# Output projections of two chunks accumulated in one PSUM group, and matmuls without a reader ahead of TensorE's waits

## Chip, cores and metric

One Trainium2 chip, eight cores, one launch. A batch row is worked on by two cores (cores 0 and 1 take row 0, and so on); both do all the layers for the row's 512 tokens, and each gives one half of them (256) in the last stage. The metric is the device time in microseconds of the slowest of the eight cores. The executable program is the same on all of them; which half a core gives is an input.

## What is computed

The input `x` is 4 x 512 x 512. The reference, cut to its three stages (each is added to the running `x`):

```
x = x + attn_stack(layernorm(x))      # 2 layers: retention + FFN (512 -> 2048 -> 512, gelu)
x = x + quant_mlp(layernorm(x))       # int8 "smooth quantised" MLP, weights per batch row
x = x + moe_ffn(layernorm(x))         # shared SwiGLU (2048 wide) + routed SwiGLU (256 wide)

def smooth_quant_linear(x, w):        # x [T, D], w [O, D]
    s   = sqrt(max|x| over T / max|w| over O)
    xs, ws = x / s, w * s
    x_scale, w_scale = row maxima of |xs|, |ws| / 127
    x_q, w_q = clip(round(xs / x_scale)), clip(round(ws / w_scale))
    return x_q @ w_q.T * x_scale * w_scale.T
quant_mlp: h = smooth_quant_linear(x, w[512, 512]); a = silu(h[:, :256]) * h[:, 256:]
           smooth_quant_linear(a, ctx[512, 256])
```

In both layers of the first stage the head-wise part and the FFN end in an output projection whose result is added to the residual: `ret = (...) @ Wo + x` and `x = gelu(...) @ W2 + b2 + ret`.

## The kernel before, in words

Every product of the first and third stage is made of numbers split in two fp32r parts, high and low; `split_product` (L192 to L197) issues three matmuls for one product (high x high L195, high x low L196, low x high L197). ScalarE or GpSimd round the high parts, VectorE and GpSimd form the low parts (`low`, L1006; `round_high`, L1492; `split_in_rest`/`split_in` on GpSimd, L1515).

The work is cut into **chunks** (4 per attention or FFN stage: 2 heads, or 512 hidden columns) and **halves** of 256 tokens. One **item** is a chunk and a half. A stage runs 8 items (NI) in the order of `ITEMS`: (chunk 0, half 0), (1, 0), (0, 1), (1, 1), (2, 0), (3, 0), (2, 1), (3, 1). So items 2j and 2j+1 always have the same half. Items are numbered n through both layers (16 of attention, 16 of FFN).

The **output projection** of an item goes to PSUM banks 6 and 7, one for each 128 tokens: `attn_out(n)` (L439 to L453) with one split product per bank, `ffn_out(m)` (L523 to L538) with four. It is issued by TensorE one or two items late. VectorE's `add_out` (L1110 to L1114) then adds each bank to the residual `X` and signals `a_added` or `f_added`. TensorE waits for that signal before it starts the next item's product in the same bank. The layer norms of the next stage wait for the adds of their half.

No planner orders the work. Each engine's queue is written out by hand, item by item, in one function per engine (`attn_item`, `ffn_item`, then `quant_first`, `quant_second`, the MLP), and the engines are tied by semaphores. An engine blocks at the first wait in its queue that is not met.

The **quantised stage** is a chain of small steps between the engines. For TensorE:

- `quant_turn(1)` (L587): after the last FFN product, transposes the normed rows of half 1 (L597), each 128 rows as VectorE delivers them (`norm_rows`, L1045). VectorE takes column maxima (L1289), makes the smoothing ratio; GpSimd takes the root (L1568) and scales the weights (L1586).
- `quant_first` (L607): 16 transposes of scaled x (L613) and 16 of the scaled weights (L620); VectorE's row maxima (L1326, L1330); ScalarE rounds (L932, L936); GpSimd and VectorE make integers (L1590, L1593, L1334, L1340); bf16 transposes (L630, L642), a row of scales (`scale_row`, L604) between them; VectorE clips out of PSUM (L1337, L1343); 16 bf16 matmuls of 128x512 (L650). VectorE's queue has an own sum (L1346) after the clips, then scales each result (L1352), and multiplies it with its silu (L1356).
- `quant_second` (L654): the same for the second linear, with less of everything (L660, L667, L673, L680, L604, L689, L696).
- `mlp_turn` (L700) transposes the normed rows for the last stage (L704), then the MLP starts with `mlp_head(0)` (48 matmuls of 256 columns), the router's 24 matmuls of 8 columns, and goes on with 9 chunks without a pause.

Most banks are free in the quantised stage at one time or another; bank 2 and bank 7 are those that the change uses.

Of the kernel before, what the change touches and what calls it, by code (L numbers as in the profile page):

```python
# [5 lines left out]
P = 128  # L6
# [7 lines left out]
HT = HALF // P  # L14
# [60 lines left out]
def decoder_kernel(nc, x, wa_attn, wb_attn, wa_ffn, wb_ffn, params, b2, consts, decay,  # L75
# [6 lines left out]
    with ExitStack() as ctx:  # L82
# [127 lines left out]
        def norm_number(kind, idx):  # L210
# [7 lines left out]
            return 4 + 4 * LAYERS + idx + (3 if kind == "m" else 0)  # L218

# [85 lines left out]
        def _(pe):  # L305
# [133 lines left out]
            def attn_out(n, part=range(HT)):  # L439
# [4 lines left out]
                for t in part:  # L444
# [4 lines left out]
                    if n:  # L449
                        pe.wait_ge(s["a_added"], HT * (n - 1) + t + 1)  # L450
                    cols = slice(t * P, (t + 1) * P)
                    split_product(pe, bank[6 + t][:, :], (gated[:, n % 2, 0, cols], gated[:, n % 2, 1, cols]),
                                  (WB[:, g % 2, 0, 0:DIM], WB[:, g % 2, 1, 0:DIM]), True, True).then_inc(s["a_out"], 1)  # L453

            def attn_item(l, i):
# [24 lines left out]
                if i == 1:  # L480
                    if l:
                        pe.wait_ge(s["f_added"], HT * l * NI)
                    ln_turn(2 * l, 1, ATTN_LN_BANKS)
# [39 lines left out]
            def ffn_out(m, part=range(HT)):  # L523
# [6 lines left out]
                for t in part:  # L530
                    if i == 0:
                        pe.wait_ge(s["a_added"], HT * ((l + 1) * NI - 1) + t + 1)
                    else:
                        pe.wait_ge(s["f_added"], HT * (m - 1) + t + 1)
                    for k in range(FT):
                        mm = split_product(pe, bank[6 + t][:, :], hl(H[:, m % 2], k, slice(t * P, (t + 1) * P)),
                                           (w[0][:, k, :], w[1][:, k, :]), k == 0, k == FT - 1)
# [48 lines left out]

            def quant_turn(h):  # L587
# [4 lines left out]
                if h:  # L592
                    pe.wait_ge(s["qn_max"], KT)
                for t in range(HT * h, HT * h + HT):
# [12 lines left out]
            def quant_first():  # L607

                pe.wait_ge(s["f_added"], HT * LAYERS * NI)
# [26 lines left out]

                pe.wait_ge(s["qw_round"], 2)
# [7 lines left out]

                pe.wait_ge(s["qx_clip"], 2)
# [7 lines left out]
            def quant_second():  # L654
                K = QI // P
                for t in range(TT):
                    pe.wait_ge(s["q_act"], t + 1)
# [5 lines left out]

                for k in range(K):
# [6 lines left out]
                for t in range(TT):  # L671
# [19 lines left out]
                mm.then_inc(s["qw_iturned"], 1)  # L691
                pe.wait_ge(s["qx_clip"], 3)
# [7 lines left out]
            def mlp_turn():  # L700
                for done, t in enumerate(M_ORDER):
# [58 lines left out]
            mlp_turn()  # L760
            pe.wait_ge(s["m_hi"], KT)
# [236 lines left out]
        def _(dve):  # L998
# [135 lines left out]
            def attn_item(l, i):  # L1134
# [14 lines left out]
                if i == NI - 1:  # L1149
                    add_out(n - 2, "a_out", "a_added")  # L1150
                    dve.wait_ge(s["a_added"], HT * (n - 1))
# [521 lines left out]
```

## Time and profile before

| | |
|---|---|
| median of 3 runs | 559.16 us (559.07 to 560.75) |
| the profiled execution | 559.55 us |
| span of its slowest core (6), first to last instruction | 557.8 us |
| spans of the eight cores | 550.2 to 557.8 us; after core 6 come core 3 with 554.6 and core 7 with 553.9 |
| TensorE busy | 492.4 us (88%), 3400 matmuls |
| VectorE busy | 391.8 us (70%) |
| GpSimd busy | 243.1 us (44%) |
| ScalarE busy | 205.7 us (37%) |

The page gives, for 40 equal slices of the span, the clock that TensorE was granted in tenths of full speed: 9 or more nearly everywhere, 8 and 7 at the turns between stages, and 5 to 8 in the slices from 418 to 488 us. Full speed is 2.4 GHz, and 0.50 means 1.2 GHz.

How to read it: all trace rows are of core 6, the slowest, unless a core is named. A timeline row gives start, duration from the first start to the last end of the merged instructions, engine, line, what is written and read, the shape, the count, and in brackets the time that the engine stood idle before it and the instruction that ended the idleness. The profiled execution's time less the span of its slowest core is 1.75 us, which lies around the span.

### The profile page before, as it was taken

What the parts mean: (1) busy time and instruction counts of PE and PEld (TensorE: products, weight loads), DVE (VectorE), ACT (ScalarE), POOL (GpSimd) and SP (SyncE); (2) the same over time, 40 slices, a digit from 0 to 9 for tenths busy, and PEclk for the clock granted to TensorE, in tenths of its full rate; (3) what the DMA queues carried; (4) which work ended last, traced back from release to release, by engine and by line L of the source; (5) the groups of instructions that cost most, each with busy time, mean ns of one, the idle gap of its engine ahead of it and who ended that gap; (6) DMA issues with size and microseconds to landing.
All of it is one profiled execution on the core that took longest, in us unless ns stands there. A gap on an engine that the chain in (4) does not pass through costs nothing.

```text
span 557.8 us, 8593 instructions; the slowest of 8 cores (550.2 to 557.8 us)
## 1 busy us (share of the span) xinstructions
PE 492.4 (88%) x3400; PEld 447.4 (80%) x3400; DVE 391.8 (70%) x598; ACT 205.7 (37%) x391; POOL 243.1 (44%) x181
## 2 busy tenths in 40 slices
PE   1689999877999999999998789999995665999997
PEld 1589999876899988989998688899975433999996
DVE  6778677858757276685778577588576885579893
ACT  1444544452423232445544434144211531243320
POOL 4533742734363273227527333642514601447651
PEclk9999999889999999999999789999996576899999
DMA  8503203403322020022042724212120100035521
GB/s 230 173 2 114 77 1 152 152 1 95 133 76 95 20 75 1 1 96 95 2 139 88 221 99 170 78 55 97 20 88 9 46 31 0 1 128 212 189 77 38
DMA packets 10343, 47.06 MB, mean 84 GB/s; under 512 B 1728, under 2 KB 2112, under 8 KB 5952
## 3 DMA queue, kind: packets, MB, share of 16 engines
q1 hardware_dynamic: 10016, 46.42, 23.6%
q8 instruction: 27, 0.44, 0.3%
q10 hardware_dynamic: 288, 0.09, 0.1%
q14 instruction: 12, 0.10, 0.1%
HBM read 45.99 MB, written 0.52 MB: 83 GB/s over the span
## 4 chain that ended last, share of the span: by engine, by line
PE 63%; DVE 14%; issue 11%; POOL 8%; ACT 4%; DMA 1%; POOLq 0%; DVEq 0%; ACTq 0%
PE bank L195 18%; PE bank L197 17%; PE bank L196 17%; DVE x_rows L1045 2%; POOL w_in L1515 2%; DVE stats L1032 2%; POOL ffn_hidden L1492 2%; PE bank L386 2%; PE bank L429 2%; POOL w_in L1492 1%; POOL rstd L1501 1%; DVE x_turned L1062 1%; POOL y_rstd L1496 1%; PE bank L413 1%; DVE x_turned L1006 1%
## 5 line engine op out<-in xcount | busy, mean ns | idle before, releaser
L195 PE MATMUL bank<-x_turned,w_in 128*128 128x256 f32 x528 | 155.2, 294 | 7.3 <-DVE x_turned L1006 6.3
L197 PE MATMUL bank<-x_turned,w_in 128*128 128x256 f32 x528 | 153.2, 290 | 0.0
L196 PE MATMUL bank<-x_turned,w_in 128*128 128x256 f32 x528 | 153.1, 290 | 0.0
L195 PEld LDWEIGHTS bank<-x_turned,w_in 128*128 128x128 f32 x528 | 105.2, 199 | 9.2 <-issue 6.7
L196 PEld LDWEIGHTS bank<-x_turned,w_in 128*128 128x128 f32 x528 | 105.3, 199 | 0.8
L197 PEld LDWEIGHTS bank<-x_turned,w_in 128*128 128x128 f32 x528 | 105.1, 199 | 0.0
L1492 POOL TENSOR_TENSOR ffn_hidden<-hidden,one 128x512 fp32r<-128x512 f32 x41 | 49.1, 1202 | 111.7 <-ACT hidden L900 71.8
L1006 DVE TENSOR_TENSOR ffn_hidden<-hidden,ffn_hidden 128x512 fp32r<-128x512 f32 x41 | 56.2, 1381 | 42.9 <-POOL ffn_hidden L1492 42.9
L1515 POOL TENSOR_TENSOR w_in<-raw_in,w_in 128x1024 fp32r<-128x1024 f32 x25 | 64.6, 2583 | 2.0
L195 PE MATMUL bank<-w_out,ffn_hidden 128*128 128x512 f32 x164 | 64.7, 394 | 0.0
L196 PE MATMUL bank<-w_out,ffn_hidden 128*128 128x512 f32 x164 | 64.1, 391 | 0.0
L197 PE MATMUL bank<-w_out,ffn_hidden 128*128 128x512 f32 x164 | 63.9, 390 | 0.0
L1114 DVE TENSOR_TENSOR resid<-resid,bank 128x512 f32<-128x512 f32 x64 | 43.2, 681 | 25.1 <-PE bank L197 25.1
L900 ACT ACTIVATE hidden<-bank,params 128x256 f32<-128x256 f32 x64 | 30.2, 474 | 72.9 <-PE bank L197 72.7
L1492 POOL TENSOR_TENSOR w_in<-raw_in,one 128x1024 fp32r<-128x1024 f32 x25 | 47.6, 1903 | 0.4 <-PE bank L197 0.4
L1006 DVE TENSOR_TENSOR w_in<-raw_in,w_in 128x1024 fp32r<-128x1024 f32 x23 | 44.8, 1947 | 1.2 <-ACT w_in L782 1.1
L195 PE MATMUL bank<-w_in,x_turned 128*128 128x256 f32 x128 | 38.4, 300 | 4.3 <-DVE x_turned L1006 4.1
L788 ACT ACTIVATE w_out<-raw_out 128x1024 fp32r<-128x1024 f32 (+2 forms) x25 | 30.0, 1201 | 31.6 <-PE bank L197 31.6
L1501 POOL TENSOR_TENSOR rstd<-var_eps,minus_half 128x2 f32<-128x2 f32 (+1 forms) x17 | 11.6, 685 | 58.4 <-DVE var_eps L1040 58.2
L196 PE MATMUL bank<-w_in,x_turned 128*128 128x256 f32 x128 | 36.9, 289 | 0.0
L197 PE MATMUL bank<-w_in,x_turned 128*128 128x256 f32 x128 | 36.9, 288 | 0.0
L1006 DVE TENSOR_TENSOR w_out<-raw_out,w_out 128x1024 fp32r<-128x1024 f32 (+2 forms) x27 | 36.5, 1351 | 0.1
(199 smaller groups left out, 937.8 us busy)
## 6 DMA issues: line engine op xcount, KB each, us to landing
raw_in<-wa_mlp_dram SPq DMA_DIRECT2D x9, 1024.0 KB, 6.1
raw_in<-wa_attn_dram SPq DMA_DIRECT2D x8, 1024.0 KB, 6.2
raw_in<-wa_ffn_dram SPq DMA_DIRECT2D x8, 1024.0 KB, 7.5
raw_out<-wb_ffn_dram SPq DMA_DIRECT2D x8, 1024.0 KB, 5.6
raw_out<-wb_mlp_dram SPq DMA_DIRECT2D x9, 512.0 KB, 3.2
raw_out<-wb_attn_dram SPq DMA_DIRECT2D x8, 256.0 KB, 3.4
quant_area_attn<-quant_w_dram SPq DMA_DIRECT2D x1, 1024.0 KB, 7.3
quant_area_attn<-x_rows_dram SPq DMA_DIRECT2D x1, 1024.0 KB, 12.4
```

Source lines behind the costliest of these rows:

```text
L195: pe.matmul(out_, wh, vh, start=start, stop=False)
L196: pe.matmul(out_, wh, vl, start=False, stop=False)
L197: return pe.matmul(out_, wl, vh, start=False, stop=stop)
L386: mm = pe.matmul(bank[2 + r][:, j * HALF:HALF + j * P], kT[rows, n % 2, kp, keys], qT[rows, n % 2, qp, rest], start=(kp, qp) == (0, 0), st ...
L429: mm = pe.matmul(bank[5][:, at_:at_ + HEAD], yT[:, r, t * P:(t + 1) * P], centre[:, :], start=True, stop=True)
L788: act.activation(WB[:, g % 2, 0, 0:n], rawB[:, g % 2, 0:n], ACT.Copy).then_inc(s["wb_hi"], 1)
L900: act.activation(hid[:, ft, :], bank[ft][:, 0:HALF], ACT.Gelu_apprx_tanh, bias=b1[:, l * CHUNKS + c, ft:ft + 1]).then_inc(s["f_gelu"], 1)
L1006: return dve.tensor_tensor(dst, full, f(hi), ALU.subtract)
L1114: dve.tensor_tensor(resid(h)[:, t, :], resid(h)[:, t, :], bank[6 + t][:, :], ALU.add).then_inc(s[added], 1)
L1492: return pool.tensor_tensor(hi, full, one[:, 0:1].to_broadcast([P, n]), ALU.mult)
L1501: pool.tensor_tensor(rstd[:, cols], ve[:, cols], mhalf[:, cols], ALU.pow).then_inc(s["norm_pow"], 1)
L1515: pool.tensor_tensor(WA[:, g % 2, 1, 0:WSPLIT], rawA[:, g % 2, 0:WSPLIT], f(WA[:, g % 2, 0, 0:WSPLIT]), ALU.subtract).then_inc(s["wa_lo_po ...
```

## The change

Two edits that don't touch each other.

**Pairs.** The product of an even item opens the PSUM group in banks 6 and 7 and leaves it open, and the product of the following odd item adds to it. `add_out` returns at once for an even item; for an odd one it adds the sum of both. The counts of `a_added` and `f_added` become those of pairs.

**Matmuls without a reader.** `keep_running(bank, n)` issues n bf16 matmuls of 128 x 512 with the identity as both operands, into a bank that holds nothing at that time. Eleven calls put 80 of them into TensorE's queue (one call is in a loop of four, with 2 each time).

```
+        def pairs_before(n):
+            return n // 2
 in attn_out(n):
-                    if n:
-                        pe.wait_ge(s["a_added"], HT * (n - 1) + t + 1)
+                    if n and n % 2 == 0:
+                        pe.wait_ge(s["a_added"], HT * (pairs_before(n) - 1) + t + 1)
...
-                                  (WB[:, g % 2, 0, 0:DIM], WB[:, g % 2, 1, 0:DIM]), True, True).then_inc(s["a_out"], 1)
+                                  (WB[:, g % 2, 0, 0:DIM], WB[:, g % 2, 1, 0:DIM]), n % 2 == 0, n % 2 == 1).then_inc(s["a_out"], 1)
 in ffn_out(m):
-                    else:
-                        pe.wait_ge(s["f_added"], HT * (m - 1) + t + 1)
+                    elif i % 2 == 0:
+                        pe.wait_ge(s["f_added"], HT * (pairs_before(m) - 1) + t + 1)
...
-                                           (w[0][:, k, :], w[1][:, k, :]), k == 0, k == FT - 1)
+                                           (w[0][:, k, :], w[1][:, k, :]), k == 0 and i % 2 == 0, k == FT - 1 and i % 2 == 1)
+            def keep_running(o, n):
+                for _ in range(n):
+                    pe.matmul(o[:, :].rearrange("p (a n) -> p a n", a=4), identb[:, :],
+                              identb[:, :].unsqueeze(1).to_broadcast([P, 4, P]), start=True, stop=True)
 in quant_turn(1), ahead of the transposes L597:
+                    pe.wait_ge(s["ident_copied"], 1)
+                    keep_running(bank[2], 8)
 in quant_first(), ahead of L613:
+                keep_running(bank[2], 12)
 ahead of L630:
-                pe.wait_ge(s["ident_copied"], 1)
                 pe.wait_ge(s["qx_round"], 2)
+                keep_running(bank[2], 3)
 ahead of L642, then ahead of L650:
                 scale_row(bank[6])
+                keep_running(bank[7], 3)
...
+                keep_running(bank[7], 5)
 in quant_second(), in the loop over t ahead of L660; ahead of L667; ahead of L680; ahead of L696:
+                    keep_running(bank[7], 2)
...
+                keep_running(bank[7], 10)
...
+                keep_running(bank[7], 4)
...
+                keep_running(bank[2], 4)
 in mlp_turn(), ahead of L704; then ahead of mlp_head(0):
+                keep_running(bank[2], 20)
...
+            keep_running(bank[2], 3)
 in add_out (VectorE):
+                if n % 2 == 0:
+                    return
```

The other waits for `a_added` and `f_added` (before the layer norms, the b2 add and the quantised stage) get the counts of pairs, and stay where they were.

## Rows read from the trace of the kernel before

**Rows 1.** Spans and granted clock of all cores, the slowest one.

```profile
core 6: 557.8 us, clock 0.945
```

**Rows 2.** Timeline of TensorE, end of the FFN and quantised stage.

```profile
406.43 1.06 PE L597 MATMUL bank<-ident,quant_area_attn 128*128 128x128 f32 x8 [0.95 <-DVE quant_area_attn L1045]
...
420.86 2.02 PE L597 MATMUL bank<-ident,quant_area_attn 128*128 128x128 f32 x8 [2.46 <-DVE quant_area_attn L1045]
426.47 3.65 PE L613 MATMUL bank<-ident,quant_area_xt 128*128 128x128 f32 x16 [3.59 <-ACT quant_area_xt L924]
...
434.49 0.38 PE L630 MATMUL bank<-ident_bf,quant_area_h 128*128 128x128 bf16 x4 [1.93 <-POOL quant_area_h L1590]
...
442.75 6.43 PE L650 MATMUL bank<-quant_area_h 128*128 128x512 bf16 x16 [1.26 <-DVE quant_area_h L1343]
...
454.32 0.84 PE L667 MATMUL bank<-ident,quant_area_xt 128*128 128x128 f32 x4 [2.96 <-ACT quant_area_xt L952]
...
458.67 2.02 PE L604 MATMUL bank<-ident,quant_scales 128*128 128x128 f32 x8
460.48 1.06 PE L689 MATMUL bank<-ident_bf,quant_area_h 128*128 128x128 bf16 x8
462.42 1.02 PE L696 MATMUL bank<-quant_area_h 128*128 128x512 bf16 x4 [0.88 <-DVE quant_area_h L1390]
468.41 2.11 PE L704 MATMUL bank<-ident,x_rows 128*128 128x128 f32 x8 [4.97 <-DVE x_rows L1045]
471.50 0.55 PE L195 MATMUL bank<-x_turned,w_in 128*128 128x256 f32 x1 [0.98 <-ACT x_turned L981]
...
475.69 0.33 PE L196 MATMUL bank<-x_turned,w_in 128*128 128x256 f32 x1
...
479.09 0.28 PE L197 MATMUL bank<-x_turned,w_in 128*128 128x256 f32 x1
```

**Rows 3.** Windows: stretch, busy PE, PEld, DVE, ACT, POOL, granted clock, DMA.

```profile
428.00:430.00 2.00, 2.00 (x11) 2.00 (x11) 0.49 (x1) 0.00 (x0) 1.50 (x2) 0.50 0.00 0
...
432.00:434.00 2.00, 0.56 (x6) 0.32 (x3) 1.93 (x5) 1.55 (x3) 0.69 (x1) 1.00 0.00 0
```

**Rows 4.** Timeline of VectorE in the quantised stage.

```profile
429.51 2.48 DVE L1326 TENSOR_REDUCE quant_scales<-bank 128x1 f32<-128x512 f32 x4 [2.46 <-PE bank L613]
...
438.01 2.81 DVE L1340 TENSOR_SCALAR quant_area_h<-quant_area_attn 128x512 bf16<-128x512 f32 x2
...
442.52 1.58 DVE L1346 SCALAR_TENSOR_TENSOR x_affine<-resid,own_half,x_affine 128x1024 f32<-128x1024 f32 x1
...
445.08 0.75 DVE L1352 SCALAR_TENSOR_TENSOR quant_area_xt<-bank,quant_scales,hidden 128x512 f32<-128x512 f32 x1 [0.98 <-PE bank L650]
...
449.88 0.99 DVE L1356 TENSOR_TENSOR quant_area_attn<-quant_area_attn,quant_area_xt 128x256 f32<-128x256 f32 x2
...
458.98 0.76 DVE L1386 TENSOR_SCALAR quant_area_h<-quant_area_attn 128x512 bf16<-128x512 f32 x2
```

**Rows 5.** Timeline of core 0, same stage, where L630 had the full clock.

```profile
429.65 0.38 PE L630 MATMUL bank<-ident_bf,quant_area_h 128*128 128x128 bf16 x4 [2.52 <-POOL quant_area_h L1590]
...
431.10 0.73 PE L630 MATMUL bank<-ident_bf,quant_area_h 128*128 128x128 bf16 x8 [0.15 <-DVE quant_area_h L1334]
...
437.90 5.83 PE L650 MATMUL bank<-quant_area_h 128*128 128x512 bf16 x16 [1.26 <-DVE quant_area_h L1343]
```

**Rows 6.** Timeline of core 2, VectorE behind L650 at the full clock.

```profile
439.83 0.75 DVE L1352 SCALAR_TENSOR_TENSOR quant_area_xt<-bank,quant_scales,hidden 128x512 f32<-128x512 f32 x1 [0.86 <-PE bank L650]
...
444.02 0.43 DVE L1356 TENSOR_TENSOR quant_area_attn<-quant_area_attn,quant_area_xt 128x256 f32<-128x256 f32 x1 [0.15 <-ACT quant_area_attn L942]
```

**Rows 7.** The page's groups: the adds to the residual.

```profile
L1114 DVE TENSOR_TENSOR resid<-resid,bank 128x512 f32<-128x512 f32 x64 | 43.2, 681 | 25.1 <-PE bank L197 25.1
```

**Rows 8.** The chain that ended last: first and last of its four adds.

```profile
100.33 1.24 DVE resid L1114 x2
...
418.44 0.70 DVE resid L1114
```

More of the change, by code:

```diff
@@ L481, in attn_item @@
                     if l:
-                        pe.wait_ge(s["f_added"], HT * l * NI)
+                        pe.wait_ge(s["f_added"], HT * pairs_before(l * NI))
                     ln_turn(2 * l, 1, ATTN_LN_BANKS)
@@ L531, in ffn_out @@
                     if i == 0:
-                        pe.wait_ge(s["a_added"], HT * ((l + 1) * NI - 1) + t + 1)
-                    else:
-                        pe.wait_ge(s["f_added"], HT * (m - 1) + t + 1)
+                        pe.wait_ge(s["a_added"], HT * (pairs_before((l + 1) * NI) - 1) + t + 1)
+                    elif i % 2 == 0:
+                        pe.wait_ge(s["f_added"], HT * (pairs_before(m) - 1) + t + 1)
                     for k in range(FT):
                         mm = split_product(pe, bank[6 + t][:, :], hl(H[:, m % 2], k, slice(t * P, (t + 1) * P)),
-                                           (w[0][:, k, :], w[1][:, k, :]), k == 0, k == FT - 1)
+                                           (w[0][:, k, :], w[1][:, k, :]), k == 0 and i % 2 == 0, k == FT - 1 and i % 2 == 1)
                     mm.then_inc(s["f_out"], 1)
@@ L607, in quant_first @@
             def quant_first():
-                pe.wait_ge(s["f_added"], HT * LAYERS * NI)
+                pe.wait_ge(s["f_added"], HT * pairs_before(LAYERS * NI))
+                keep_running(bank[2], 12)
                 for k in (0, 2, 1, 3):
@@ L1150, in attn_item @@
                     add_out(n - 2, "a_out", "a_added")
-                    dve.wait_ge(s["a_added"], HT * (n - 1))
+                    dve.wait_ge(s["a_added"], HT * pairs_before(n - 1))
                     ln_stats(2 * l + 1, 0)
@@ L1164, in attn_item @@
                     add_out(l * NI - 1, "f_out", "f_added")
-                    dve.wait_ge(s["f_added"], HT * l * NI)
+                    dve.wait_ge(s["f_added"], HT * pairs_before(l * NI))
                 if i == 0:
@@ L1220, in ffn_item @@
                 if i == 1:
-                    dve.wait_ge(s["a_added"], HT * (n + 1))
+                    dve.wait_ge(s["a_added"], HT * pairs_before(n + 1))
                     ln_stats(2 * l + 1, 1)
@@ L1226, in ffn_item @@
                     if last:
-                        dve.wait_ge(s["f_added"], HT * (m - 1))
+                        dve.wait_ge(s["f_added"], HT * pairs_before(m - 1))
                         norm_stats(resid(0), "qn", 0)
@@ L1230, in ffn_item @@
                     else:
-                        dve.wait_ge(s["f_added"], HT * (m - 1))
+                        dve.wait_ge(s["f_added"], HT * pairs_before(m - 1))
                         ln_stats(2 * l + 2, 0)
@@ L1261, in ffn_item @@
                     dve.wait_ge(s["b2_loaded"], 16 * LAYERS)
-                    dve.wait_ge(s["f_added"], HT * m)
+                    dve.wait_ge(s["f_added"], HT * pairs_before(m))
                     dve.tensor_tensor(Xh, Xh, b2row[:, l, :].unsqueeze(1).to_broadcast([P, HT, DIM]), ALU.add).then_inc(s["b2_added"], 1)
@@ L1280, in quant_norm_second @@
                     add_out(last, "f_out", "f_added", (t,))
-                    dve.wait_ge(s["f_added"], HT * last + t + 1)
+                    dve.wait_ge(s["f_added"], HT * pairs_before(last) + t + 1)
                     norm_stats(resid(1), "qn", 1 + t, (t,))
```

## The prediction

> **What bounds the kernel.** I read the spans of all cores first: core 6 ends last, at 557.8 us [rows 1], and every row that I use is its own unless I name another. Next came the page's slices of the span. TensorE is busy for 88% of it, and it is granted its full clock except at the turns between stages and in one long stretch, 418 to 475 us. This is the quantised stage and the first matmuls of the MLP, so I read the timeline there. TensorE has many short bursts, each ended by a wait for another engine: the brackets in [rows 2] give idle times of 2.46, 3.59, 1.93, 1.26, 2.96, 0.88, 4.97 and 0.98 us. The bursts run mostly at the lower clock. The reader sees it in prices: 16 fp32 transposes take 3.65 us at 426.47, 0.228 us each, while eight of the same took 1.06 us at 406.43, 0.133 each [rows 2]. The windows confirm it: granted clock 0.50 (1.2 GHz) in 428 to 430, 1.00 (2.4 GHz) in 432 to 434 [rows 3]. The MLP also starts low: 20 matmuls of 256 columns take 471.50 to 475.69, 0.21 us each; the 28 after them take 0.12 each, up to 479.09 [rows 2]. Last I asked in each part of the stage who is late: TensorE, or VectorE.
>
> **Part 1, pairs.** 32 of the 64 adds L1114 go, 32 x 0.68 = 22 us of VectorE's time [rows 7]. I price them at nothing. The chain that ended last holds four entries of this line, from 100.33 to 418.44 [rows 8], and all four are adds of odd items (5 and 7, then 5 of the second layer, and the last item of all), which stay, and which now wait for the same TensorE product as before. The other adds stand in front of work that itself waits for TensorE or ScalarE: VectorE was idle for 25.1 us before these adds, waiting for TensorE [rows 7]. TensorE's list of waits has none for a residual add, so the waits taken away were met in time. The cover is TensorE's own matmul stream, which is the bound there; if it were gone, an item would gain at most its two adds, 1.36 us. No wait is added: an even item's product waits for the preceding odd item's add, as before, and the matmuls are as many as before. Bounds: a loss of 0, a gain of 1.4 (one item's adds, should a turn between stages hang on them).
>
> **Part 2, the matmuls without a reader.** 80 bf16 matmuls of 512 columns. At the lower clock such a matmul costs about 0.40 us (6.43 for 16), at the full one at most 0.255 (1.02 for four, with the tail of the last) [rows 2]; I take 0.22, between half of 0.40 and this. At 0.22 they are 17.6 us of work in the idle time. Each group stands ahead of a wait, so it costs nothing as long as it ends before the wait is met: 8 x 0.22 = 1.8 against 2.46; 12: 2.6 against 3.59; 5: 1.1 against 1.26; 10: 2.2 against 2.96; 4 ahead of L696: 0.88 against 0.88; 20: 4.4 against 4.97; 3 ahead of the MLP: 0.66 against 0.98 [rows 2]. They fit, but only at the full clock. What they bring, if TensorE keeps the full clock from 418 us on, part by part:
>
> - L597, the second group of four: about 0.1, as only its first transpose is waited for.
> - L613: VectorE's first row maximum starts at 429.51 after an idle 2.46 [rows 4], 3.04 us after the first transpose, when the 13th has landed. At the full clock 13 take 13 x 0.133 = 1.7. Gain 1.3. The maxima behind it are 2.48 us of VectorE's work, back to back, so the gain passes through.
> - L630 to L650: nothing. VectorE makes the last integers from 438.01 to 440.82 [rows 4], and TensorE waits for it. Core 0 had the full clock in L630 (eight transposes in 0.73) and still took 429.65 to 437.90, 8.25 us, from L630 to L650; core 6 took 434.49 to 442.75, 8.26 [rows 2, 5].
> - L650: VectorE's first scaling starts at 445.08, after 0.98 idle, although its own sum L1346 ended at 442.52 + 1.58 = 444.10 [rows 4]. At the full clock the first product is there by then: 0.98 gained. From the first scaling to the last silu product core 6 took 445.08 to 450.87, 5.79 us [rows 4]; core 2, with the full clock, 439.83 to 444.45, 4.62 [rows 6]. Another 1.17. Together 2.15. VectorE is then the bound.
> - L604 and L689: 2.02 becomes 1.0, and 1.06 becomes about 0.73 [rows 2, 5]. From 458.5 that gives 460.2. VectorE's integers end at 458.98 + 0.76 = 459.74 [rows 4], four transposes (0.4) later is 460.1. Before it was 461.54. Gain 1.3.
> - L704: the last four transposes at half the time, with the copies behind them: 0.3.
> - The MLP's start: 20 x (0.21 - 0.12) = 1.8.
>
> Gains: 0.1 + 1.3 + 2.15 + 1.3 + 0.3 + 1.8 = 6.95 us. Against this stand groups that come late. In the stretch of transposes from 430 to 441 there are only 3 + 3 + 5 of the new matmuls, and the clock may fall there again; then 8 of them cost 8 x 0.18 = 1.4 us more, and the five ahead of L650 come late. That would cost up to 1.3. I put 0.5 for it, as the matmuls lie densely from 434 on and the clock should be back for L650. Sum: 6.95 - 0.5 = 6.45.
>
> Here the trace and the Trainium skill differ. The row first: in 428 to 430 TensorE did only fp32 transposes, and after 32 of them the clock was 1.00 [rows 3]. Transposes did raise it. The page "TensorE: Matmul & The Clock Gate", section "Part 4: PE-mode transpose", says that the clock's upper level does not engage for transposes, which don't count as busy in the same way. By that rule the stretch from 430 to 441 would run low whatever fills it, which is the first rival below; the trace has one case against it.
>
> **Rivals.**
> 1. *The clock falls in the middle.* Between the 12 matmuls and the 3 ahead of L630 come some 2 us of idle time and transposes paced by GpSimd's scaling. If the clock falls there and comes back only within L650, the 2.15 is lost and 1.3 is paid: 6.95 - 2.15 - 1.3 = 3.5 us, so 555.7. For it: the clock was 1.00 in 432 to 434 [rows 3], and L650 began at the lower one again [rows 2], so it fell between the bursts of this very place. Against it: L650 then follows five dense matmuls. Chance 0.17.
> 2. *The groups are late at the lower clock.* Place: ahead of each wait. Price with 0.40 each, against the same idle times [rows 2]: 8 cost 3.2 - 2.46 = 0.7; 12 cost 1.2; 5 cost 0.7; 10 cost 1.0; 4 cost 0.7; 20 cost 8.0 - 4.97 = 3.0; the twos ahead of L660 about 1. Sum 8.3, with none of the gains: 567.5, slower. It decides where a matmul takes more than gap over count: 4.97 / 20 = 0.25 us for the twenty, 0.30 for the twelve. For it: VectorE's and ScalarE's waits behind are all on one chain. Against it: the clock is 1.00 when the stage begins, and it came up after 4.2 us of dense matmuls at 471.50 [rows 2], so a long group raises it itself. Chance 0.07 (a part of it is enough for slower).
> 3. *It cancels.* The matmuls with identity operands hold the clock in places only, and gains and late groups meet: within 1.6 us of before. Chance 0.05.
> 4. *Pairs bring something of their own*, up to 1.4 us, on top of the whole of part 2, or the late groups cost nothing: 550.4 to 551.2. Chance 0.08.
>
> **The numbers.** The sum is made against the profiled execution, 559.55 us, of which the span is 557.8 and 1.75 lie around it; the median of the runs is 0.39 lower, 559.16. 559.55 - 6.45 = 553.1; less 0.39, 552.7. The other cores lose the same parts of the stage, and the next slowest is 3.2 us behind, so core 6's kind of execution stays the slowest. My forecast's own range is 551 to 554.5, chance 0.63. For 8 in 10 I go down to 550.2 (everything fits, and the pairs' bound of 1.4) and up to 556.8 (rival 1 with another microsecond of late groups). About 0.3%, 1.7 us, is what a measurement of this kernel can tell from no change. Faster by more than this: 0.63 + 0.17 + 0.08 = 0.88. Within: 0.05. Slower: 0.07.
>
> **What would show it.** Right: granted clock near 1.00 from 418 to 482 us but for short dips; the sixteen transposes L613 in about 2.1 us instead of 3.65; L650 at 0.22 each and the scalings L1352 back to back behind L1346; L604 in 1.0; the MLP's first matmuls at 0.12 from the start; the stage from L597's second group to the MLP shorter by 5 us; the time from the span's start to 418 as before, with 32 adds L1114. Wrong: waits of VectorE for L613, L650 or L689 that are as long as before, one of the new groups ending after its wait was met, or a gain before 418 us. After the router's matmuls of 8 columns I expect the same dip as before.

## The result, and the profile after

The changed kernel takes 552.55 us (median of 4 runs), the kernel before 559.72 in the same comparison. The ratio is 0.9856, with a 95% interval of 0.9812 to 0.99: faster by 1.4%. One of the four runs, 574.04, was in a slower state in which the cores of a die are granted a lower clock, and the ratio is made of the other kind of runs, 549.16 to 553.21. The profiled execution took 553.21 us; the prediction gave 553.1 for it, and 552.7 for the median.

The page of the kernel after, with the lines that answer to the table of before:

```profile
span 551.4 us, 8717 instructions; the slowest of 8 cores (541.2 to 551.4 us)
## 1 busy us (share of the span) xinstructions
PE 497.0 (90%) x3478; PEld 446.2 (81%) x3480; DVE 373.9 (68%) x566; ACT 205.4 (37%) x391; POOL 244.8 (44%) x181
...
PEclk9989999978999999999999999999999899899999
...
L1137 DVE TENSOR_TENSOR resid<-resid,bank 128x512 f32<-128x512 f32 x32 | 21.6, 681 | 8.7 <-PE bank L197 8.7
```

TensorE has 80 more matmuls (two records are missing) and yet only 4.6 us more busy time, since what it did before now runs faster. VectorE has 32 adds fewer, 21.6 us of them left of the 43.2 in [rows 7]. The granted clock no longer sinks in the last third of the span but for two slices with an 8.

The spans and mean clocks of three cores:

```profile
core 0: 551.4 us, clock 0.977
...
core 2: 541.2 us, clock 0.986
...
core 6: 550.7 us, clock 0.981
```

Core 6 went from 557.8 us at 0.945 [rows 1] to 550.7 at 0.981. It is the core to compare with [rows 2], because its quantised stage begins at nearly the same time. The new lines of the stage are L594 (the matmuls without a reader), L609 (before L597), L626 (L613), L643 (L630), L665 (L650), L616 (L604), L707 (L689), L715 (L696) and L724 (L704). The timeline of TensorE, core 6, after:

```profile
420.98 0.66 PE L609 MATMUL bank<-ident,quant_area_attn 128*128 128x128 f32 x4 [0.62 <-DVE quant_area_attn L1066]
...
422.47 2.75 PE L594 MATMUL bank<-ident_bf 128*128 128x512 bf16 x12
426.44 1.97 PE L626 MATMUL bank<-ident,quant_area_xt 128*128 128x128 f32 x16 [1.22 <-ACT quant_area_xt L945]
...
432.56 0.82 PE L594 MATMUL bank<-ident_bf 128*128 128x512 bf16 x3 [2.28 <-ACT quant_area_attn L953]
...
441.46 3.40 PE L665 MATMUL bank<-quant_area_h 128*128 128x512 bf16 x15 [0.50 <-DVE quant_area_h L1366]
...
454.64 1.11 PE L616 MATMUL bank<-ident,quant_scales 128*128 128x128 f32 x8
...
457.44 0.81 PE L715 MATMUL bank<-quant_area_h 128*128 128x512 bf16 x3 [0.23 <-issue]
458.08 4.48 PE L594 MATMUL bank<-ident_bf 128*128 128x512 bf16 x20
463.59 0.66 PE L724 MATMUL bank<-ident,x_rows 128*128 128x128 f32 x4 [1.03 <-DVE x_rows L1066]
...
466.34 0.36 PE L195 MATMUL bank<-x_turned,w_in 128*128 128x256 f32 x1 [0.45 <-issue]
```

Read it against [rows 2]. The start of the first transposes hasn't moved: 420.86 before, 420.98 after. The first sixteen transposes take 1.97 instead of 3.65, the big product 3.40 for 15 records instead of 6.43 for 16, and the scale row 1.11 instead of 2.02. The twenty matmuls take 4.48, 0.22 each, and 1.03 us of idle time is left behind them. The MLP starts at 466.34 instead of 471.50.

The windows of core 6 show why: the columns are the stretch, its length, the busy times of PE, PEld, DVE, ACT and POOL, the granted clock, and DMA.

```profile
430.00:437.00 7.00, 4.17 (x37) 2.69 (x35) 6.48 (x15) 5.56 (x9) 3.96 (x4) 1.00 0.00 0
437.00:446.00 9.00, 6.80 (x43) 3.56 (x42) 8.62 (x12) 3.03 (x6) 4.57 (x3) 1.00 0.33 93
446.00:466.00 20.00, 16.13 (x94) 8.62 (x92) 16.43 (x41) 5.97 (x13) 3.32 (x4) 1.00 0.03 12
```

TensorE is idle for some 40% of 430 to 437 and keeps 2.4 GHz all the same. VectorE is busy for 8.62 of the 9 us from 437 to 446: there it is the bound. Its timeline, core 6, after:

```profile
428.12 2.48 DVE L1349 TENSOR_REDUCE quant_scales<-bank 128x1 f32<-128x512 f32 x4 [1.01 <-PE bank L626]
...
436.42 3.01 DVE L1363 TENSOR_SCALAR quant_area_h<-quant_area_attn 128x512 bf16<-128x512 f32 x2
...
441.02 1.71 DVE L1369 SCALAR_TENSOR_TENSOR x_affine<-resid,own_half,x_affine 128x1024 f32<-128x1024 f32 x1
442.65 1.40 DVE L1375 SCALAR_TENSOR_TENSOR quant_area_xt<-bank,quant_scales,hidden 128x512 f32<-128x512 f32 x2
...
446.51 0.42 DVE L1379 TENSOR_TENSOR quant_area_attn<-quant_area_attn,quant_area_xt 128x256 f32<-128x256 f32 x1
...
458.29 1.41 DVE L1417 SCALAR_TENSOR_TENSOR quant_area_attn<-bank,quant_scales,hidden 128x512 f32<-128x512 f32 x2 [1.21 <-PE bank L715]
```

The row maxima L1349 start 1.68 us after the first transpose (426.44 to 428.12), where it was 3.04. The scalings L1375 now stand back to back behind the sum L1369: the 0.98 of [rows 4] is gone.

Cut at the first big transposes, the first big product, the last product, and the MLP's first matmul, core 6 gives this (for the last two rows: the MLP's head up to the router, and the rest up to the span's end):

| stretch | before | after | gain | predicted |
|---|---|---|---|---|
| L613 to L650 | 16.28 | 15.02 | 1.26 (14.80 and 1.48 in most cores; the record of the first L665 is missing here, which adds 0.22) | 1.3 |
| L650 to L696 | 19.67 | 15.98 | 3.69 | 2.15 + 1.3 = 3.45 |
| L696 to the MLP | 9.08 | 8.90 | 0.18 (with the missing record the other way: -0.03) | 0.3 |
| MLP's head | 7.71 | 5.83 | 1.88 | 1.8 |
| the rest | 78.59 | 78.53 | 0.06 | 0 |

Ahead of L613, 0.12 us is lost up to the first transposes and 0.15 gained from there. The sum is 7.1 us, 557.8 - 550.7.

### The profile page after: what moved, and what is told of

Its sections match the earlier page's. It is cut to its first block, busy times and chain, and to the rows that moved or that the text cites. A ratio compares the mean times of both kernels' runs of the same rounds, so it can differ in the third digit from the quotient of the medians.

```text
span 551.4 us, 8717 instructions; the slowest of 8 cores (541.2 to 551.4 us)
## 1 busy us (share of the span) xinstructions
PE 497.0 (90%) x3478; PEld 446.2 (81%) x3480; DVE 373.9 (68%) x566; ACT 205.4 (37%) x391; POOL 244.8 (44%) x181
## 4 chain that ended last, share of the span: by engine, by line
PE 64%; DVE 13%; issue 10%; POOL 9%; ACT 3%; DMA 1%; POOLq 0%; ACTq 0%; DVEq 0%
PE bank L195 19%; PE bank L196 18%; PE bank L197 18%; POOL w_in L1538 2%; DVE x_rows L1066 2%; DVE stats L1053 2%; POOL w_in L1515 2%; POOL ffn_hidden L1515 2%; PE bank L390 2%; PE bank L433 2%; POOL rstd L1524 1%; DVE x_turned L1027 1%; DVE x_turned L1083 1%; POOL y_rstd L1519 1%; PE bank L417 1%
## 5 line engine op out<-in xcount | busy, mean ns | idle before, releaser
L197 PEld LDWEIGHTS bank<-w_out,ffn_hidden 128*128 128x128 f32 x164 | 30.8, 188 | 6.7
```

What stands on the lines that cost most here:

```text
L197: return pe.matmul(out_, wl, vh, start=False, stop=stop)
```

## The experiments

Each was compared with the kernel before in alternating runs on one chip. Ratios are to that kernel, with 95% intervals. The change itself stands at 0.9856 [0.9812, 0.99]. The theory: all the gain is the clock, held by the matmuls without a reader, and the pairs are worth nothing. The rival: the pairs carry part of it.

**1. The pairs alone** (e1_pairs): `keep_running` and all its calls removed.

```
-                keep_running(bank[2], 20)
...
-            keep_running(bank[2], 3)
```

> Pairs alone, none of the matmuls without a reader. My theory: the removed adds lay beside TensorE's stream, so the time is that of before, 559 to 560 us (within 0.3%), and the quantised stage has its old gaps and its old clock. Rival (VectorE set free lets the turns between stages run earlier): 1 to 3 us faster than before, the gain made before 418 us of the span.

Measured: 560.45 us against 559.95, ratio 1.0013 [0.9977, 1.0049]. The bound of 1.4 us of gain lies inside this interval, so it can't be excluded. But the spans of the cores run from 550.3 to 557.8 us, where they ran from 550.2 to 557.8, and experiment 9 shows no gain of the pairs that can be measured either.

**2. The matmuls alone** (e2_fill): every product closes its own PSUM group again, 64 adds.

```
-                                  (WB[:, g % 2, 0, 0:DIM], WB[:, g % 2, 1, 0:DIM]), n % 2 == 0, n % 2 == 1)
+                                  (WB[:, g % 2, 0, 0:DIM], WB[:, g % 2, 1, 0:DIM]), True, True)
...
-                if n % 2 == 0:
-                    return
```

> The matmuls without a reader alone, adds after every item as before. My theory: the whole gain of the change, 6.5 to 8 us faster than before (about 552). Rival (pairs carry a part): clearly less than the whole change brought, 4 to 5.5 us.

Measured: 553.23 us, 0.9879 [0.9835, 0.9923]. The interval contains the change's 0.9856, and the two overlap for most of their length. The matmuls carry the gain; a share of about 1 us for the pairs lies within the noise.

**3. Only the groups at the end** (e3_fill_mlp): the 20 ahead of L704 and the 3 ahead of the MLP; the other groups removed.

```
-                keep_running(bank[2], 12)
...
-                    keep_running(bank[7], 2)
```

> The change with only the 20 matmuls ahead of the MLP's transposes and the 3 ahead of its first product; the other 57 left out. My theory by the terms of the sum: 1.8 (MLP's start) + 0.3 (L704) = 2.1 us faster than before, at most 1 us less if the twenty begin at the lower clock and end late. Rival (the MLP's start is where nearly everything is gained, the rest of the stage is VectorE's): 5 us or more.

Measured: 557.89 us, 0.9968 [0.9939, 0.9997], a gain of 1.8 us (the interval allows 0.2 to 3.4). The MLP's head took 5.82 us in every core, as in the change, where it took 7.3 to 8.1 before. So this term stands alone, but a part of it was lost again ahead of it: the stretch from the last product to the MLP is 9.1 to 10.2 us here, where it was 9.1 to 9.5. The same kernel also shows the late group of rival 2, where the twenty begin at the lower clock (core 2):

```profile
455.66 1.87 PE L706 MATMUL bank<-quant_area_h 128*128 128x512 bf16 x4 [0.88 <-DVE quant_area_h L1404]
457.32 6.33 PE L594 MATMUL bank<-ident_bf 128*128 128x512 bf16 x20
463.49 1.04 PE L715 MATMUL bank<-ident,x_rows 128*128 128x128 f32 x8
```

They took 6.33 us instead of 4.48. The eight transposes behind them had piled up and ran in one burst, and the stretch from the last product to the MLP was 10.18 us, against 9.11 in core 1 of the change. In this kernel the long group is safe only where shorter ones have held the clock up ahead of it.

**4. Twice as many** (e4_double): 160 matmuls.

```
-                for _ in range(n):
+                for _ in range(2 * n):
```

> Each group of matmuls without a reader twice as long (160 instead of 80). My theory: the groups then end after their waits are met, at 0.22 us each: about 1.1 + 1.4 + 0.3 + 0.8 + 1 + 1.4 + 0.9 + 3.4 + 0.2 = 10.5 us slower than the change, so 2 to 4 us slower than before. Rival (TensorE passes such matmuls quickly, or VectorE is the bound anyway): within 3 us of the change.

Measured: 564.12 us, 1.0066 [1.0034, 1.0098]; the difference of the ratios to the change is 2.1 points, 11.8 us. TensorE, core 1:

```profile
442.77 4.08 PE L665 MATMUL bank<-quant_area_h 128*128 128x512 bf16 x16
...
463.41 8.80 PE L594 MATMUL bank<-ident_bf 128*128 128x512 bf16 x40
472.04 1.04 PE L724 MATMUL bank<-ident,x_rows 128*128 128x128 f32 x8
```

No idle time stands in brackets any more: at these places the group ends after its wait was met, and what is behind it is late. The 40 matmuls alone take 8.80 us where the gap was 4.97 [rows 2]. It tells a free group from a costly one: here every matmul beyond the gap is paid.

**5. Transposes in their place** (e5_transposes): five fp32 transposes of the identity for three of the matmuls, about the same time.

```
-                for _ in range(n):
-                    pe.matmul(o[:, :].rearrange("p (a n) -> p a n", a=4), identb[:, :],
-                              identb[:, :].unsqueeze(1).to_broadcast([P, 4, P]), start=True, stop=True)
+                for j in range((5 * n + 2) // 3):
+                    pe.transpose(o[:, j % 4 * P:(j % 4 + 1) * P], ident[:, :], ident[:, :])
```

> The change with fp32 transposes of the identity (128 columns) in place of the bf16 matmuls of 512 columns, five for three, so that a group lasts as long at the full clock (20 x 0.22 = 4.4 us, 34 x 0.133 = 4.5). Theory of the trace (transposes hold the clock like other matmuls, as in the windows 428 to 434 of before): the granted clock stays near 1.00 in the quantised stage and the time is that of the change within 1.5 us. Rival, the rule of the page TensorE: Matmul & The Clock Gate of the Trainium skill (transposes don't count as busy in the same way): the clock falls to 0.50 as in before, a transpose costs 0.228, the groups of 34 and 20 end late, and the time is that of before or up to 5 us slower.

Measured: 553.02 us, 0.9888 [0.9848, 0.9928], the same as the change within the intervals. TensorE of core 6, then one of its windows:

```profile
454.26 3.87 PE L594 MATMUL bank<-ident 128*128 128x128 f32 x34
459.77 0.66 PE L723 MATMUL bank<-ident,x_rows 128*128 128x128 f32 x4 [1.64 <-DVE x_rows L1065]
```

```profile
430.00:437.00 7.00, 4.87 (x50) 3.98 (x50) 6.20 (x10) 4.56 (x7) 5.79 (x5) 1.00 0.01 2
```

Between the last FFN product and the first big product, at 437.63, TensorE has nothing but transposes here, and the eight fp32 matmuls of the scale row (L615, from 431.29), and the granted clock is 1.00 in every window from 416 to 437. Core 3 shows 1.00 in the same place of the stage; in core 0 the clock fell from 434 to 437.6, as it did in the change at this place. The stretches L626 to L665 and L665 to L715 are 14.80 and 15.98 us in nearly all cores, as in the change. In three cores (1, 2 and 4) the MLP's head took 6.42 to 6.65 us instead of 5.83, so there the clock fell late, and why in these three stays open. The rule of the Trainium skill, page "TensorE: Matmul & The Clock Gate", section "Part 4: PE-mode transpose", by which the upper level does not engage for transposes, is not borne out in this case: the measurement decides. What these runs show is that transposes held the clock where it was up already, and in 428 to 434 of the kernel before [rows 3] that it rose during them.

**6. Without the groups in the middle** (e6_no_mid): the 3, 3 and 5 ahead of L630, L642 and L650 removed.

```
-                keep_running(bank[2], 3)
...
-                keep_running(bank[7], 3)
...
-                keep_running(bank[7], 5)
```

> The change without the 3 + 3 + 5 matmuls between 430 and 441 us. My theory: the clock is low there in more cores and still low when the 16 bf16 products begin, so that part of the 2.15 us that they gained is lost: 1 to 2 us slower than the change. Rival (this stretch is VectorE's and GpSimd's, and the products' own density brings the clock up): within 0.5 us of the change.

Measured: 556.37 us, 0.9922 [0.9892, 0.9951]. Core 5, the slowest:

```profile
436.72 2.02 PE L616 MATMUL bank<-ident,quant_scales 128*128 128x128 f32 x8
...
442.79 5.30 PE L662 MATMUL bank<-quant_area_h 128*128 128x512 bf16 x16 [1.36 <-DVE quant_area_h L1363]
```

L616 and the product ran in part at 1.2 GHz, and VectorE waited in the scalings again. The stretch L650 to L696 was 17.04 to 18.88 us, against 15.98; L613 to L650 stayed at 14.80 in five of eight cores and was at most 15.07 (15.29 where the record of the first product is missing). The ratio is worse than that of the change by 0.7 points, 3.7 us, but the intervals overlap; the stretch itself gives 1.1 to 2.9 us. Another part lies elsewhere: in core 5 and core 7 the time from the router to the end is 80.1 us, where it is at most 78.7 in the change. This is rival 1, made on purpose: the clock falls in the middle, and the price sits behind L650.

**7. The router in four parts** (e7_route_mixed): its 24 narrow matmuls spread between the four runs of the MLP's head.

```
-                mlp_head(j)
-                if j == 0:
-                    route()
-                else:
+                mlp_head(j, route if j == 0 else None)
+                if j:
```

> The change with the router's 24 matmuls of 8 columns spread over the first MLP chunk, six behind each twelve of 256 columns, instead of all together behind it. My theory: their narrow stretch is what lets the clock fall to 0.50 for 3.4 us some 1 us after it, in most cores; spread, the clock stays up, 1.7 us faster than the change. Rival (the dip has another cause, or VectorE's later gate products make TensorE wait): no difference, or slower by up to 1 us.

Measured: 553.1 us, 0.9886 [0.9828, 0.9944], no gain. In the change, core 6 shows a dip after the router, which core 2 doesn't have: one window of each, core 6 first.

```profile
475.00:480.00 5.00, 5.00 (x31) 5.00 (x31) 4.93 (x7) 0.72 (x2) 3.74 (x2) 0.66 0.00 0
```

```profile
466.00:471.00 5.00, 5.00 (x43) 5.00 (x44) 4.75 (x6) 1.49 (x3) 4.73 (x3) 1.00 0.00 0
```

31 matmuls in 5 us against 43. From the MLP's first matmul to the end it costs 1.5 us: 84.4 in cores 0, 1, 3, 6, 7, and 82.9 in cores 2, 4, 5. With the router in four parts the dip was gone in all eight cores, and yet this time was 84.3 in all of them. The earlier router logits bring VectorE's router work forward, and TensorE then waits for VectorE once (core 6):

```profile
488.19 0.39 PE L195 MATMUL bank<-x_turned,w_in 128*128 128x256 f32 x1 [0.76 <-DVE w_in L1030]
```

That wait costs 0.9 us from chunk to chunk, and each of the six later MLP chunks takes TensorE 5.82 to 5.86 us for its head, where it takes 5.75 in the change: together the 1.5 us that the missing dip had gained. Why the later heads are longer isn't shown.

**8. The same matmuls at the turns** (e8_turns): groups of 4, 12 and 8 at the turn from attention to FFN of each layer, where the clock fell too.

```
+                    keep_running(bank[4], 4)
                     ln_turn(2 * l + 1, 0, ATTN_LN_BANKS)
...
+                    if i == 0 and ft == 0:
+                        keep_running(bank[0], 12)
...
+                        keep_running(bank[4], 8)
                         turn_back(n)
```

> The change with 4 + 12 + 8 more matmuls without a reader in each layer, ahead of TensorE's waits at the turn from attention to FFN: before the layer norm's transposes, before the first FFN product, before the last turn back. TensorE idles 1.15, 2.94 and 2.05 us there in before and has two dips of the clock of 3.4 us or more behind. My theory: the dips go, 2 x 1.7 us per layer in core 6 and more, so 3 to 6 us faster than the change, and the spans of the eight cores lie closer together. Rival (the groups fill the gaps but the work behind them is VectorE's and GpSimd's chain): within 1 us of the change.

Measured: 550.14 us, 0.983 [0.9791, 0.987]. The window of core 6 at the second turn, in the change and then here:

```profile
300.00:316.00 16.00, 10.28 (x78) 9.64 (x76) 12.92 (x17) 7.26 (x15) 9.69 (x7) 0.88 0.41 140
```

```profile
300.00:316.00 16.00, 14.51 (x107) 11.81 (x105) 11.60 (x14) 8.10 (x15) 8.31 (x5) 1.00 0.52 162
```

The clock is 1.00 throughout, and the spans drew together: 544.3 to 548.9 us, where they were 541.2 to 551.4. But the ratio is better by only 0.26 points, 1.5 us, within the intervals. This missed the size expected of it. No core is as fast as core 2 of the change. So the clock is not the main cost of the turns. Nor is it all that differs here: VectorE's cast of x and the subtraction behind it are long in all eight cores and at both turns, where in the change only cores 0, 6 and 7 have both rows long at both turns. Core 2, with 0.42 and 0.69 at its first turn in the change, has now (the subtraction behind this cast took 2.74):

```profile
111.76 1.78 DVE L1087 CAST x_turned<-x_affine 128x512 fp32r<-128x512 f32 x1
```

So a part of what the clock brought was taken back by this, and the eight cores drew together because all of them now have it.

**The cause at the turns.** Core 2 of the change is 10.2 us faster than core 0 with the same program. What differs most is VectorE's work at the turns. Core 0, after, VectorE:

```profile
105.97 3.02 DVE L1066 TENSOR_SCALAR x_rows<-resid,mean_var,rstd 128x512 f32<-128x512 f32 x2 [0.16 <-POOL rstd L1524]
...
113.13 1.78 DVE L1083 CAST x_turned<-x_affine 128x512 fp32r<-128x512 f32 x1
114.94 2.71 DVE L1027 TENSOR_TENSOR x_turned<-x_affine,x_turned 128x512 fp32r<-128x512 f32 x1
```

and its GpSimd:

```profile
105.91 2.35 POOL L1529 TENSOR_TENSOR w_in<-raw_in,w_in 128x1024 fp32r<-128x1024 f32 x1
...
112.65 1.98 POOL L1515 TENSOR_TENSOR w_in<-raw_in,one 128x1024 fp32r<-128x1024 f32 x1
114.71 2.40 POOL L1538 TENSOR_TENSOR w_in<-raw_in,w_in 128x1024 fp32r<-128x1024 f32 x1
```

Each VectorE row that is long began while a GpSimd row was running, and ended 0.3 to 0.7 us after it: 114.91 after 114.63, 117.65 after 117.11, the norms at 108.99 after 108.26. In core 2 the same cast takes 0.42 and the low part 0.69, since GpSimd starts 0.6 us after the cast began and not before it; it is GpSimd that is longer then, 2.29 us for the split that takes 1.89 alone. The two norms are long (3.02 or 3.03) in core 2 and in every other core too, so they are a cost but no difference between the cores. The cast and the subtraction make core 0 3.4 us longer than core 2 at the first turn and 1.8 at the second (2.27 against 2.71 for the subtraction there). Core 0 was 1.6 us later before the first turn, the dip after the router is 1.5, and the remaining 1.9 stays open.

The Trainium skill, page "SBUF — State Buffer", section "Who interferes with whom", says that a VectorE instruction in a two-port mode contends with GpSimd for a shared pair of ports, that whoever issues first has the pair for the whole instruction, and that the other blocks until then. The rows agree.

**9. The same without pairs** (e9_turns_nopairs): experiment 8 with the PSUM groups of experiment 2. This and the next three kernels ran on another chip, where the kernel before took 562.28 us, so only ratios and kernels of this chip compare. Cores 4 to 7 of this chip show a lower granted clock in these profiles (here 0.972 to 0.982, cores 0 to 3 0.990 to 0.996) and take longer for the MLP (86.4 to 89.5 us against 82.9 to 85.9), so they set the time.

```
-            return n // 2
+            return n
...
-                if n % 2 == 0:
-                    return
```

> As e8_turns (groups in the quantised stage and at the turns), but with an add after every item, without the pairs. My theory: pairs bring nothing; from the second linear's bf16 products to the MLP all kernels with pairs take 0.37 us more than those without at the same clock, so this one is 0.3 us faster than e8_turns or the same. Rival (with the dips gone VectorE becomes the bound at the turns and the pairs begin to pay): 1 us or more slower than e8_turns.

Measured: 0.9853 [0.9827, 0.9879]. It overlaps with experiment 8. With held turns, too, the pairs show no gain that can be measured. Experiment 10, which has the pairs and ran on the same chip, took 553.74 us against 554.55 here. It did settle one detail: the stretch L696 to the MLP is 8.74 us in the cores where it is 9.09 with pairs.

**10. The router in two halves** (e10_route_halves): experiment 8, with half of the router's matmuls after each half of the MLP's head.

```
+                    if between:
+                        between(r)
...
-            def route():
+            def route(t):
```

> As e8_turns, with the router's 24 narrow matmuls in two parts of 12, behind each half of the first MLP chunk. In e7_route_mixed the dip went (worth 1.5 us), but the MLP took as long as with it, 0.76 us of it a wait for VectorE's low parts of chunk 2. My theory: with m_up only 1.3 us later than in the change instead of 2.6 the wait is gone, and if the clock stays up the MLP takes 82.9 us in all cores, 0.5 to 1.5 us faster than e8_turns. Rival: twelve narrow ones are enough for the dip, no difference.

Measured: 0.9841 [0.9814, 0.9868], not to be told from experiments 8 and 9. From the MLP's start to the end it took 83.7 us in cores 0 to 3, between the 82.9 and 84.4 of the change, and 86.1 to 87.4 in cores 4 to 7, which end last.

**11. GpSimd waits for VectorE at the turns** (e11_pool_waits): the change, and two waits on GpSimd, which start its splits of weights behind VectorE's norms and low parts. Nothing else is moved.

```
 in GpSimd's attn_item, ahead of its split of w_in, last item:
+                    pool.wait_ge(s["ln_rows"], 2 * (2 * l + 1) + 2)
 in GpSimd's ffn_item, ahead of its split of w_in:
+                if i == 0:
+                    pool.wait_ge(s["ln_low"], KT // 2 * (2 * (2 * l + 1) + 1))
```

> The change with two waits in GpSimd's queue: its low parts of the first FFN chunk wait for VectorE's normed rows, and its parts of the second FFN chunk for VectorE's low parts of x. In core 6 of before, VectorE's two norms of rows take 3.03 us beside GpSimd's 2.35 us subtraction, and a cast and a subtraction take 2.08 + 2.71 us beside GpSimd's copies, against 0.42 + 0.69 in core 4, where GpSimd began later. Theory: VectorE and GpSimd slow each other there, and whether they meet sets the turn's length and part of the spread between the cores; apart, the two norms take 1.1 and the pair 1.1 us, TensorE's idle time at the turn goes, 4 to 7 us faster than the change. Rival: the delayed parts make TensorE wait for the FFN's weights instead, same or slower.

Measured: 545.0 us (544.63 to 545.91), 0.9699 [0.9674, 0.9724]. It is faster than the change by 1.6 points, 8.7 us, more than expected, and the intervals are far apart. The change itself didn't run on this chip, but experiments 9 and 10 did, with 554.55 and 553.74 us: 9.6 and 8.7 us more than here. In cores 0 to 3 alone the spans are 536.8 to 537.6 us, where they are 544.2 to 547.7 in those two. VectorE of core 0:

```profile
104.68 1.00 DVE L1066 TENSOR_SCALAR x_rows<-resid,mean_var,rstd 128x512 f32<-128x512 f32 x2 [0.15 <-POOL rstd L1524]
...
110.64 0.42 DVE L1083 CAST x_turned<-x_affine 128x512 fp32r<-128x512 f32 x1
111.09 0.69 DVE L1027 TENSOR_TENSOR x_turned<-x_affine,x_turned 128x512 fp32r<-128x512 f32 x1
```

and its GpSimd:

```profile
105.76 2.38 POOL L1529 TENSOR_TENSOR w_in<-raw_in,w_in 128x1024 fp32r<-128x1024 f32 x1 [1.12 <-DVE x_rows L1066]
...
111.86 1.89 POOL L1515 TENSOR_TENSOR w_in<-raw_in,one 128x1024 fp32r<-128x1024 f32 x1 [1.60 <-DVE x_turned L1027]
```

The norms take 1.00 instead of 3.02, the last cast 0.42 instead of 1.78 and the low part 0.69 instead of 2.71: 2.0 + 1.4 + 2.0 = 5.4 us, less 0.6 for the first cast (1.01 where it was 0.44; it began at 108.39, while GpSimd's L1544 ran from 108.10 to 109.11), at each of two turns. Core 0 of the change has the same long rows at its second turn (3.02, 1.78, 2.71), and they are short here. The first transposes of half 1 in the quantised stage (L609) start between 407.1 and 410.6 us in all cores, where they started between 413.0 and 421.7 in the change. Core 2 of the change, the one without the long cast, is the one at 413.0; its norms were long as well.

**12. Both** (e12_turns_pool): experiment 11 with 2, 3 and 8 matmuls at the turns.

```
+                    keep_running(bank[4], 2)
...
+                        keep_running(bank[0], 3)
...
+                        keep_running(bank[4], 8)
```

> e11_pool_waits with 2 + 3 + 8 matmuls without a reader at the turns. Theory: 1 to 2 us faster than e11_pool_waits, as the last dips at the turn (behind the wait for the turned-back y) go. Rival: the gaps are closed by then and the groups only cost, up to 2 us slower than e11_pool_waits.

Measured: 546.25 us, 0.9699 [0.967, 0.9728]: nothing on top, so with the collision gone more clock at the turns brings nothing that can be measured. Experiment 11 is the best version, and the simpler one.

## Why the prediction was right, and where not

- **Pairs at nothing.** Held within the noise. Experiment 1 gave 1.0013, and the start of the first quantised transposes is the same within 0.12 us. The idle time before the adds sank from 25.1 [rows 7] to 8.7 us: VectorE does half of the adds, and waits for TensorE in other places.
- **L597, 0.1.** The stretch from the first transposes to L613 went from 5.61 to 5.46 us.
- **L613, 1.3 us.** VectorE's maxima start 1.68 us after the first transpose, against a reckoned 1.7; the stretch gained 1.48 in most cores. Experiment 6 keeps it, since the 12 matmuls ahead of L613 remain.
- **L630 to L650, nothing.** Held. From L613 on, nothing more was gained or lost up to L650 than the maxima gave: VectorE's last integers (L1363, 3.01) end at 439.43, and TensorE waits for them.
- **L650, 2.15, with L604 and L689, 1.3.** Together 3.45 against 3.69 measured. The wait of 0.98 ahead of the first scaling is gone, and from there to the last silu product it took 442.65 to 446.93, 4.28 us, a bit less than the 4.62 taken from core 2.
- **L704, 0.3.** This term missed. Its own part held (the last transposes to the MLP took 2.75 instead of 3.09 us, 0.34), but 0.37 was lost just ahead of it: VectorE's idle time before the last scaling (L1417) is 1.21 us where it is 0.84 without pairs at the same clock. All eight cores of the change show 1.21 or 1.22, and all eight of experiment 2 show 0.84 or 0.85. Experiment 1 has the same 0.37 over before. So it belongs to the pairs. Against it stand 0.1 us, by which L650 to L696 is shorter with pairs (15.97 against 16.08), so their price in this stage is a loss of about 0.27 us and not nothing. What it consists of stays open; the instructions at this place are the same in both kernels.
- **The MLP's start, 1.8.** Measured 1.88 in core 6, and the head took the same 5.82 us in experiment 3, where the groups ahead of it are the only ones.
- **0.5 for groups that come late.** This step failed in its size: it wasn't needed. The clock did fall in the middle in cores 0, 1, 3, 5 and 7, as in this window of core 0,

```profile
434.00:438.00 4.00, 3.60 (x26) 3.13 (x24) 3.35 (x8) 3.31 (x5) 2.88 (x4) 0.57 0.00 0
438.00:446.00 8.00, 6.63 (x43) 3.50 (x43) 7.62 (x11) 2.96 (x5) 4.25 (x2) 1.00 0.30 111
```

  but it was back before the five matmuls ahead of the product, and VectorE's integers hid it all: 14.80 us from L613 to L650 in these cores too. The five matmuls are what separates this from rival 1: without them and the two groups of three, the rival's price came (experiment 6).
- **Rival 2** has its mechanism in experiment 3 (6.33 us for twenty) and its price in experiment 4, but not in the change.
- **Rival 4** was priced wrongly: the late groups costing nothing is, by the prediction's own sum, 559.16 - 6.95 = 552.2, not 550.4 to 551.2, and it is what happened. Its other half, a gain of the pairs, wasn't seen.
- **The signs of being wrong.** One of them did appear, without harm: the groups of two ahead of L676 were no term of the prediction, and the first ended after its wait was met (VectorE's first silu product was through at 444.38, the transposes began at 445.13). The last of the four pairs was in time: VectorE ended at 446.93, and they began at 447.12.
- **The dip after the router**, expected as before, came in five of eight cores only. Where it is missing, 1.5 us are gained on top.
- **The slowest core.** I took core 6 to stay the slowest because it lost no more than the others. Core 0 ended 0.7 us later. From L613 to the router the cores gained 6.3 to 7.0 us, but when a core reaches the stage is settled before: its first transposes of half 1 start between 413.0 and 421.7 us in one execution. I didn't ask where the spread comes from, and it hid the larger gain: the collision of VectorE and GpSimd, worth 8.7 us. The prediction read the clock at those turns and not the durations of VectorE's rows there. They stood in the trace of the kernel before, in the chain that ended last, core 6:

```profile
111.89 2.01 DVE x_turned L1062
113.92 2.72 DVE x_turned L1006
```

  The other seven cores of before have this long cast at one of the two turns at most, core 6 at both (2.08 and 1.78). In the change the three cores with it at both turns, 0, 6 and 7, are the three slowest, 550.7 to 551.4 us.

The sum was 6.95 - 0.5 = 6.45, and core 6 gained 7.1. Its terms, with the missing record put right: 0.5 too much taken off, 0.24 more behind L650, 0.18 more at L613, 0.08 at the MLP's head, and 0.33 less at L704. The medians are 7.2 us apart, and by the ratio the gain is 8.1. That the forecast of 552.7 lies 0.15 us beside the median of 552.55 is in part luck: the gain was larger than the 6.45 of the sum, and the kernel before took 559.72 here and not the 559.16 from which the forecast was taken.

## What to carry to other kernels

Where TensorE has short bursts between waits, matmuls that nobody reads can hold 2.4 GHz, but only up to the idle time divided by 0.22 us each; one beyond it costs its full time, and so does a long group that starts at the lower clock. Look also at a row whose duration changes from core to core: a VectorE instruction that is three or four times as long beside a GpSimd instruction is a wait that no list of waits shows, and two semaphore waits on GpSimd brought as much on top here as 80 matmuls had. Measure parts of a change alone: one half of this one brought nothing that could be measured.

## What the runs showed of the hardware that I had not expected

- fp32 transposes hold the clock about as well as bf16 matmuls of the same total time: 0.9888 against 0.9856, and 1.00 from 416 to 437 in core 6 with nothing but transposes and the eight matmuls of a scale row. In three of eight cores it fell late in the stage.
- All eight cores run dense matmuls at a granted clock of 1.00 for most of the span; the means with held turns are 0.990 to 0.997 (experiment 8). On the second chip cores 4 to 7 stay at 0.972 to 0.982 with the same groups (experiment 9).
- VectorE beside GpSimd, same instruction, same shape: the cast of 128x512 took 0.42 us alone and 1.78 beside it, the low part 0.69 and 2.71, two norms 1.00 and 3.02.
- Whether the clock falls after 24 matmuls of 8 columns, 2.6 us of them, differs from core to core within one execution of one program.
